# One late group of slot scatters, a row gather and the eight beta additions change places in the GpSimd program of an expert feed-forward stage

### Which function is being tuned?

```python
def _L1_ffn_ref(x, Wg, bg, W1, b1, W2, b2, gamma, beta):
    logits = jnp.einsum('btd,de->bte', x, Wg) + bg
    top2_vals, top2_idx = jax.lax.top_k(logits, 2)
    scores = jax.nn.softmax(top2_vals, axis=-1)
    onehot = jax.nn.one_hot(top2_idx, E, dtype=x.dtype)
    combine = jnp.einsum('btk,btke->bte', scores, onehot)
    h = jnp.einsum('btd,edh->bteh', x, W1) + b1[None, None]
    h = jax.nn.gelu(h, approximate=False)
    y = jnp.einsum('bteh,ehd->bted', h, W2) + b2[None, None]
    out = jnp.einsum('bted,bte->btd', y, combine)
    return _layer_norm(x + out, gamma, beta)
...
x = x + _L1_xattn_ref(_layernorm(x, axis=-1), ctx_1024)
x = x + _L1_ffn_ref(_layernorm(x, axis=-1), L1_ffn_Wg, L1_ffn_bg, L1_ffn_W1, ...)
```

### Which lines change?

The second of the slot groups that stood ahead of the loop, and the two extra groups of visit 0, go; each visit now issues two groups until none is left. The 14 late groups, which were all out in visit 4, now end with one group in visit 6. The gather for visit 9 moves behind the slot groups of visit 6. The eight beta additions move from visits 9 to 16 to visits 4 to 11.

```diff
--- before.py
+++ after.py
@@ -2391,19 +2391,19 @@
             gather(1)
             slots_out(g, *late.pop(0))
             gather(2)
-            slots_out(g, *late.pop(0))
             for i in range(VISITS):
-                if i + 3 < VISITS:
+                if i + 3 < VISITS and i + 3 != EARLY:
                     gather(i + 3)
-                for c in range(2 if i else 4):
+                for c in range(2):
                     if late:
                         slots_out(g, *late.pop(0))
-                b = i - EARLY
-                if b == 0:
+                if i + 3 == EARLY:
+                    gather(i + 3)
+                if i == 4:
                     g.wait_ge(*ln_ld.all())
-                if 0 <= b < 2 * ADDED:
-                    g.dma_start(by_chunk(out[rows(b), :]), bet[:, :].unsqueeze(1).to_broadcast([128, 2, D]), accum_op=ALU.add
-                                ).then_inc(*beta_st.up(b, by=16))
+                if 0 <= i - 4 < 2 * ADDED:
+                    g.dma_start(by_chunk(out[rows(i - 4), :]), bet[:, :].unsqueeze(1).to_broadcast([128, 2, D]), accum_op=ALU.add
+                                ).then_inc(*beta_st.up(i - 4, by=16))
                 for tt in reversed(blocks(i)):
                     g.wait_ge(*(v_t if tt == blocks(i)[-1] else a_t).of("yw", i))
                     if i and tt == blocks(i)[-1]:
```

### What did one profiled run look like?

How to read it: one execution, slowest core, us unless ns; L and a number is a source line. 1 busy time by engine, 2 the same in 40 slices (tenths; PEclk the granted TensorE clock), 3 DMA queues, 4 the chain that set the end, 5 groups by cost and what they waited for, 6 DMA issues and landing times.

```text
span 1229.4 us, 24074 instructions
## 1 busy us (share of the span) xinstructions
PE 1095.7 (89%) x8282; PEld 1011.8 (82%) x8282; DVE 911.8 (74%) x1992; ACT 784.1 (64%) x1617; POOL 641.2 (52%) x573
## 2 busy tenths in 40 slices
PE   3678999988988999999999887999999999999950
PEld 2577887877876888888898777999999999999950
DVE  5787887686665666666657886899878778877868
ACT  4766666654234556555656666887778778877835
POOL 2444443442344556655644667886665544454435
PEclk8779999999899999999999988999999999999985
DMA  6644441231226579667746956556689766666539
GB/s 207 220 158 157 143 142 69 97 116 61 66 94 203 139 197 270 150 161 198 201 87 163 300 176 185 130 152 169 161 191 225 175 189 191 191 168 176 165 80 215
DMA packets 141864, 201.07 MB, mean 164 GB/s; under 512 B 28992, under 2 KB 115792, under 8 KB 134704
## 3 DMA queue, kind: packets, MB, share of 16 engines
q1 hardware_dynamic: 108880, 158.89, 39.0%
q0 software_dynamic: 32320, 40.13, 19.0%
q10 hardware_dynamic: 544, 0.52, 0.1%
HBM read 153.16 MB, written 46.48 MB: 162 GB/s over the span
## 4 chain that ended last, share of the span: by engine, by line
PE 70%; DVE 15%; DMA 4%; ACT 4%; issue 3%; POOL 2%; SPq 0%; DVEq 0%; ACTq 0%; POOLq 0%
PE pb L2198 16%; PE quad L2179 14%; PE quad L1230 13%; PE pb L1245 7%; PE pb L354 4%; PE quad L300 4%; PE pb L368 2%; DVE Dm L529 2%; PE quad L2173 2%; PE quad L2151 1%; PE pb L265 1%; PE pb L1214 1%; ACT Dm L841 1%; DMA x<-dACC 1%; DVE sm L1651 1%
## 5 line engine op out<-in xcount | busy, mean ns | idle before, releaser
L2411 POOL DMA_INDIRECT dOUT<-y,es x71 | 125.1, 1762 | 156.7 <-DVE y L2293 117.6
L2198 PE MATMUL pb<-wh,hh 128*128 128x256 f32 x568 | 163.7, 288 | 3.4 <-DVE hl L2280 3.4
L2198 PE MATMUL pb<-wh,hl 128*128 128x256 f32 x568 | 160.0, 282 | 0.0
L2198 PE MATMUL pb<-wl,hh 128*128 128x256 f32 x568 | 159.6, 281 | 0.0
L1404 POOL DMA_INDIRECT dACC<-ye,idxJ x64 | 100.3, 1567 | 97.4 <-ACT xeh L1343 46.5
L2365 ACT ACTIVATE gl<-quad,b1c 128x256 f32<-128x256 f32 (+1 forms) x312 | 124.2, 449 | 23.1 <-PE quad L2173 13.3
L2280 DVE TENSOR_TENSOR hl<-gl,hh 128x512 fp32r<-128x512 f32 (+1 forms) x156 | 98.7, 641 | 46.4 <-ACT hh L2373 46.1
L2198 PEld LDWEIGHTS pb<-wh,hh 128*128 128x128 f32 x568 | 108.1, 190 | 3.9 <-issue 2.6
L2198 PEld LDWEIGHTS pb<-wl,hh 128*128 128x128 f32 x568 | 107.4, 189 | 0.0
L2198 PEld LDWEIGHTS pb<-wh,hl 128*128 128x128 f32 x568 | 107.4, 189 | 0.0
L1357 ACT CAST ehh<-egf 128x512 fp32r<-128x512 f32 (+1 forms) x72 | 41.2, 572 | 101.8 <-DVE egf L1285 101.8
(11 more groups left out here) (336 smaller groups left out, 3334.1 us busy)
## 6 DMA issues: line engine op xcount, KB each, us to landing
w2r<-in_W SPq DMA_DIRECT2D x39, 1024.0 KB, 5.9
MB<-dM SPq DMA_DIRECT2D x16, 1024.0 KB, 5.3
wraw<-in_Wg SPq DMA_DIRECT2D x16, 512.0 KB, 6.7
wraw<-in_Wu SPq DMA_DIRECT2D x16, 512.0 KB, 8.1
wraw<-in_Wd SPq DMA_DIRECT2D x16, 512.0 KB, 5.4
W<-in_W SPq DMA_DIRECT2D x8, 1024.0 KB, 11.1
w1p<-in_W SPq DMA_DIRECT2D x7, 1024.0 KB, 7.8
b2c<-in_b SPq DMA_DIRECT2D x39, 128.0 KB, 3.0
```

The source lines that it names most:

```text
L2198: ins = pe.matmul(bank.t[:, 0:256], a_[s][:, c, 128 * tt:128 * tt + 128], b_[n % 3][:, 256 * c:256 * c + 256], start=half == 0 and m == 0, ...
L2411: g.indirect_dma_start(out=dOUT[:, :], out_offset=bass.IndirectOffsetOnAxis(ap=es[i % 6][:, tt, 1:2].bitcast(U32), axis=0), in_=y1[i % 2][ ...
```

### What were the times without the change?

| | us |
|---|---|
| times, three executions | 1228.90, 1231.19, 1231.25 |
| the profiled execution: time, span | 1231.25, 1229.4 |
| busy in the span: PE, DVE, ACT, POOL | 1095.7, 911.8, 784.1, 641.2 |
| PE busy of the 25 us from 840 to 865 | 24.56 |
| PE busy of the 25 us from 890 to 915 | 25.00 |
| granted PE clock in both, share of full | 1.00 |
| share of time the DMA engines were busy, 840 to 865 and 890 to 915 | 0.59, 0.89 |
| one beta addition on POOL (`out<-bet`) | 1.38 |
| median from issue to landing of the load of `es`, 800 to 880 | 1.8 |
| last idle gap of PE in the chain ahead of the steady visits | 2.42 |

### What did the forecast say?

PE was taken to bound the stage, so its waits add whole: 6.2 us wait + 1 queue + 1.7 clock - 1.0 gains = 7.9, of which 7.3 was taken, giving 1238.5 us, range 1232.0 to 1243.0.

### Faster or slower?

Slower: a run takes 0.96% more time than it did.

| | before | after |
|---|---|---|
| median of 6 executions, us | 1228.84 | 1240.68 |
| lowest and highest, us | 1228.01, 1231.25 | 1234.85, 1243.24 |
| ratio, 95% interval | | 1.0096 (1.0079 to 1.0113) |
| profiled execution: span, us | 1229.4 | 1248.7 |

The change costs 11.8 us of the medians (1240.68 - 1228.84).

A forecast was written before the change was run, and what follows sets the result against it.

The forecast's parts named there:

- The time of the last slot DMA: GpSimd, visit 6: two beta additions (2.8 us) and four slot DMAs (5.1), less 2.37 idle, put its start at 849.1 us.
- The landing of the gather: Visit 9's gather: two issues take 2.4 us, then some 2 us to land, at 858.4 us.
- The allowance for a queue behind the scatter of visit 5: Slot DMAs in visit 6 may queue behind scatter 5: 1 to 2 us more wait, counted as 1.
- The clock: After PE's wait for visit 9's gather, the 24 matmuls run slower, as after an earlier gap: 1.7 us.
- The gain at the start: Fewer slot DMAs beside the z store shrink PE's gap before 760.87 us: at most 2.42 us and its clock, counted 0.8.
- The beta additions: Moved to visits 4 to 11, they leave the stretch of 0.89 DMA share: 0.2 us gained; two delay visit 6 by 2.8.
- 6.2 us of wait: PE, in order at visit 9's transposes, waits for the gathered rows from 852.2 to 858.4 us.
- in case the gather landed sooner: Visit 9's gather may land sooner than counted, so 7.3 us is taken of the 7.9 us sum.
- The rival that was named: GpSimd catches up in visits 1 to 4, the gap before 760.87 closes: near 1228.5 us; faster had chance 0.05.

### Why was the prediction right, and which of its terms were off?

The prediction was slower by 7.3 us, to 1238.5, within 1232.0 to 1243.0. Measured were 11.8 us (1228.84 to 1240.68). The direction and the mechanism held, several terms of the sum were off, and there was luck in where the time came to lie: the prediction stood on a median of 1231.19 us from three executions, and six gave 1228.84. On the base that it stood on, the measured difference would have led to 1243.0, the upper end of its range.

**The main cause.** The stage works through visits, each a tile of rows for one expert. TensorE is busy nearly without a gap in them and its program is in order: it transposes the 256 gathered rows of visit 9 right after the first W1 half of visit 8. Which rows these are stands in the slots, which GpSimd writes by small DMAs; visit 9 is the first that needs them all. In the kernel before, the last slot DMA was issued in visit 4, at 826.26 us, 25.5 us ahead of those transposes; the gather, which stands in visit 6 of GpSimd's program, was issued at 843.62, 8.2 us ahead, and TensorE did not wait. With the change the last slot DMA is issued in visit 6, the load of visit 9's slots waits for it, the gather waits for that load, and TensorE waits 9.73 us for the gather. From the end of visit 6 to that of visit 8 the changed kernel takes 35.8 us in place of 24.2, 11.6 us more, which is nearly the whole loss. Issuing four slot groups in visit 0 again, which moves the last slot DMA one visit earlier and leaves all else changed, brought the time to 1232.55 us, 0.36% above the kernel before in place of 1.1%, and the wait to 1.46 us. That shows the lateness of the last slot DMA as the cause.

**The time of the last slot DMA: right, in part by luck.** The prediction put its start at 849.1 us by adding the moved issues to GpSimd's timeline. A second profile of the changed kernel (span 1239.5 us, close to the median; the first one took 10 us longer) has it at 847.18, with visit 6 ending 1.61 us earlier than before: 848.8 on the same scale. The load of the slots was predicted at 852.1 and came at 851.8, the gather was predicted from 853.9 and came at 854.2. Issues taken away in visit 0 and ahead of it gave nothing back: GpSimd waits for VectorE's result at the scatter of visit 0, and its idle time there grew from 0.48 to 6.16 us. From there to visit 4 it issues without a gap over 0.31 us in both kernels, so what was put in front of the last slot DMA made it later. Two errors partly cancelled: the four slot DMAs took 6.2 us with their gaps where 5.1 were counted, but the two issues of the scatter of visit 5 took 3.25 us in place of 5.21.

**The landing of the gather: 2 us predicted, 6.15 measured.** This is the main step that was mis-sized, and the main reason why the wait was 9.7 us and not 6.2 (the prediction had it end at 858.4, where its own terms give 858.3; on that scale it ended at 861.8). When the last slot DMA lands, SyncE is let go with everything that stood behind its wait: two visits' biases, the slots of visit 10 and W2 loads of 1 MB each, at the very time of the gather. Their packets took 82.9% of the DMA engines' time while it was on its way. Holding the loads of visit 9 back until the gather had landed, with the loads of visit 8 issued ahead of the wait, cut the landing from 7.35 to 2.74 us, TensorE's wait from 10.9 to 6.3 and the time, as a ratio to the kernel before, from 1.0122 to 1.0069. The Trainium skill, page "DMA: Bandwidth & Descriptors", section "Queues, rings and completion order", says that each DMA engine takes packets from the queues with work in turn; by that the gather has to share with SyncE's queue, and the trace agrees: 2.74 us without SyncE's loads, and 4.67, 4.94, 6.15, 6.24 and 7.35 in the five profiles of the changed kernel and its variants that had those loads beside it. What makes it 4.67 in one and 7.35 in another is not shown.

**The allowance for a queue behind the scatter of visit 5: not there.** The prediction added 1 us in case the slot DMAs queued behind it. They landed 2.1 us after their issue, and the load of the slots came 2.98 us after the last of them, where it had been 2.96 before.

**The clock: right in kind, 1.7 us predicted.** After the wait of 9.73 us the 24 matmuls took 3.91 us in place of 2.83, and 4.88 after the wait of 7.2 us of the first profile; the transposes themselves took 1.09 in place of 0.60. Together that is 1.6 to 2.5 us. The granted clock from 840 to 865 us was 0.80 of full speed in the second profile and 1.00 before; in the first profile it was 0.50 from 865 to 870 us, the lower level of 1.2 GHz in place of 2.4. After the wait of 1.46 us, with four slot groups in visit 0, it stayed at 1.00 and the 24 matmuls took 2.83 us.

**The gain at the start: 0.8 us counted, none found.** The prediction expected the gap ahead of visit 0's first W2 product to shrink. That gap differs between executions whatever the order: it was 2.42 us in the profile before and 2.28 in one with the new order of the slots (SyncE's loads reordered); in the changed kernel's second profile it was 1.2, with a further 1.4 behind the first 24 W2 products, and the same two gaps stand in the profile with only the beta additions moved, where the slot groups stand as before.

**The beta additions: a part of the loss, but only by their place.** Moved alone in the kernel before they gave 1230.34 us, ratio 1.0007 (0.9993 to 1.0021), so neither the 0.2 us that the prediction counted as a gain nor a loss can be seen. With the late slot groups they stand in front of the last one: putting them back took the ratio to 1.0068, against 1.0108 on the repeat of the changed kernel, and TensorE's wait from 9.7 to 7.3 us. The prediction counted 2.8 us for the two that stand ahead of the last slot DMA; without them it started 1.9 us earlier (2.36 us after visit 6's result in place of 4.29). The scatter of visit 5 started 3.1 us earlier, but its two issues then took 4.43 us in place of 3.25.

**The sum.** Forecast were 6.2 us of wait, 1 of queue and 1.7 of clock, less 1.0 of gains and 0.6 in case the gather landed sooner. Measured were a wait of 9.7 and some 1.6 of clock, together 11.3 of the 11.6 us between visits 6 and 8, and no gain; the gather landed later than counted, not sooner.

**The rival that was named**, that GpSimd catches up in visits 1 to 4 and the slot DMAs are out in time, did not come about: what it saved in visit 0 was idle time there. In the first profile, where visits 3 and 4 were 4.1 us longer, the last slot DMA came 1.8 us sooner after visit 6's result; with a gather that landed in 4.67 us this left a wait of 7.2 in place of 9.7 us.

### What carries over to other kernels?

An engine that is busy for half of the time (GpSimd, 641 of 1229 us) can still hold a deadline: follow each DMA of a reordered queue to the first wait that needs all of its kind, and from there through the loads and gathers to the busiest engine, and compare each time with the slack. Size the last link under the traffic that the same release sets free: loads that queued up behind one wait start together, and a gather that took 2.74 us without them took 4.7 to 7.4 beside them. A margin of about one landing does not look safe either: with the slot DMAs one visit earlier the profiled execution still waited 1.46 us, and single executions spread from 1228.5 to 1236.8 us, though no profile shows what the slow ones waited for. Issues taken away ahead of a wait that ends by another engine's work buy nothing behind it: look where the saved time turns idle.

### What did the runs show of the hardware that was not expected?

The time from the second issue to the landing of one gather of 256 rows of 1 KB was 2.74 us with SyncE's loads held back and 7.35 without the hold, with GpSimd's program the same, while slot DMAs of 64 bytes a row landed 2.1 us after their issue even in the group directly behind an adding scatter of 256 rows. The share of the two queues during the landing (82.9% for SyncE's, 20.5% for GpSimd's) pointed to the one to hold, but did not order the landings: 82.9% went with 6.15 us, and 52.3% with 7.35.
